# Routing per batch inside the second attention, and two output products per tile

## What was changed

The routing leaves its block and becomes steps inside the units of the attention. When the output of a batch is ready, its four tiles are normalised, turned and multiplied by the gate, the top two are taken, the ranks are counted on from the batch before, and the rows are scattered; steps 5 to 17 counted from the batch's end, in the same queues as the next batch's attention. Since the totals are not known then, each expert has a region of 4096 rows (and 256 behind it), and a block's first row is looked up in a table. The table of rows grows from 9984 to 34816 rows, and it is filled with blanks in 34 pieces. The last batch's scatters and the tables of blocks stay in a small block of their own. X is written out batch by batch, and the experts' buffers `silu` and `gated` lie in X.

The odd groups' values are laid in 32 columns (a column of ones, 15 of zeros, 16 features), so that their result falls on the partitions that the even groups leave empty. Both groups are added into one tile, and the output takes two products instead of four. The parts of Q and K have one set of buffers instead of two.

```diff
-ROWS = NBLK * BLK
+ROWS = NE * T + NE * BLK
-FIRST_UNIT, LAST_UNIT = -16, NUNITS + 5
+FIRST_UNIT, LAST_UNIT = -16, NUNITS + 15

 def bank_m_events(unit):
+    for i in range(2):
+        if step_of(unit, 7 + i) is not None:
+            early.append(("turn", 2 * step_of(unit, 7 + i) + i))
+            late.append(("logits", 2 * step_of(unit, 7 + i) + i))
+    if step_of(unit, 11) is not None:
+        late.append(("ranks", step_of(unit, 11)))

 # first layer, SyncE
-                    sp.dma_start(xs_dram...broadcast_to([P, reps, PER_ZERO * WIDE])).then_inc(z_out, 16)
+                for k in range(PIECES * (t - TPB) // (NT - TPB), PIECES * (t - TPB + 1) // (NT - TPB)) if t >= TPB else ():
+                    sp.dma_start(xs_dram[k * P * PER_ZERO:(k + 1) * P * PER_ZERO].rearrange("(p r) d -> p r d", p=P),
+                                 blank[:, :, :]).then_inc(z_out, 16)

 # values and output, TensorE
-                    mm = pe.matmul(ps_o[32 * j:32 * j + VW, :], V[b % 3][:, kc, 4 * g + j, :], PT[unit % 2][:, j, :],
+                    mm = pe.matmul(ps_o[32 * j:32 * j + (2 * DH if g % 2 else VW), :], V[b % 3][g % 2][:, kc, 4 * (g // 2) + j, :], PT[unit % 2][:, j, :],
-                    for g in range(GROUPS):
-                        pe.matmul(ps_m[:, 0:D], OTn[:, g, q * P:(q + 1) * P], wo[:, g, :], start=(g == 0), stop=False)
+                    for pair in range(PAIRS):
+                        pe.matmul(ps_m[:, 0:D], OTn[:, pair, q * P:(q + 1) * P], wo[:, pair, :], start=(pair == 0), stop=False)
+                elif what == "turn":
+                    for i in range(2):
+                        for c in range(KC):
+                            mm = pe.transpose(ps_m[:, i * D + c * P:i * D + (c + 1) * P], XN[:, 2 * (n % 2) + i, c * P:(c + 1) * P], ident_f[:, :])
+                elif what == "logits":
+                    for i in range(2):
+                        for c in range(KC):
+                            mm = pe.matmul(ps_m[:, i * NE:(i + 1) * NE], xT[:, i, c, :], gw[:, c, :], start=(c == 0), stop=(c == KC - 1))
+                elif what == "ranks":
+                    counts = cnt[:, :, :].rearrange("p t e -> p (t e)")
+                    pe.matmul(ps_m[:, 0:TPB * NE], before_b[:, :], counts, start=True, stop=True)
+                    mm = pe.matmul(ps_m[:, TPB * NE:2 * TPB * NE], ones_b[:, :], counts, start=True, stop=True)

 # dividing by the sums, VectorE
-                dve.tensor_tensor(OTn[:, g % GROUPS, :], OT[:, :], ps_m, ALU.mult).then_inc(m_free, 1)
+                both = OTn[:, g % GROUPS // 2, :]
+                if g % 2 == 0:
+                    dve.tensor_tensor(both, OT[:, :], ps_m, ALU.mult).then_inc(m_free, 1)
+                else:
+                    steps.done(dve.tensor_tensor(OT[:, :], OT[:, :], ps_m, ALU.mult))
+                    steps.wait()
+                    dve.tensor_tensor(both, both, OT[:, :], ALU.add).then_inc(m_free, 1)

 # routing on VectorE, one part in a unit, behind the unit's maxima
+            GATE = {5: gate_stats, 6: gate_normalise, 9: gate_first, 10: gate_second, 11: gate_counts, 12: gate_labels, 13: gate_positions}
+                for step, part in GATE.items():
+                    if step_of(unit, step) is not None:
+                        part(step_of(unit, step))

 # scatters, GpSimd
+                for k in range(TOPK):
+                    for i in range(2):
+                        b = step_of(unit, 14 + 4 * k + i)
+                        if b is not None and b < BATCH - 1:
+                            scatter(b, k, 2 * i)
+                            scatter(b, k, 2 * i + 1)

 # the block between attention and experts
-                for k in range(TOPK):
-                    pool.wait_ge(labelled, k + 1)
-                    for t in range(NT):
-                        pool.indirect_dma_start(out=xs, ... in_=XN[:, t, :], in_offset=None).then_inc(scattered, 16)
+                for k in range(TOPK):
+                    pool.wait_ge(routing.labelled, TOPK * B + k + 1)
+                    for j in range(TPB):
+                        scatter_rows(pool, routing, xs, k, j)

 # experts, SyncE
-                    sp.dma_start(xb[p][:, :, :], xs[bass.ds(j * BLK, BLK), :]...
+                    at = sp.value_load(first_row[0:1, j:j + 1] ..., min_val=0, max_val=ROWS - BLK)
+                    sp.dma_start(xb[p][:, :, :], xs[bass.ds(at, BLK), :]...
```

More of the change, by code:

```diff
@@ L669 @@
 GROUPS = H // 4
+PAIRS = GROUPS // 2
 VW = DH + 1
@@ L745, in bank_m_events, with scatter_rows, relabel, cross_attention @@
     return early, late
-def cross_attention(nc, ctxT, mask, maskT, L1, X, tg, ident_f, stats, mu_rs, kept, ahead):
+def scatter_rows(pool, routing, xs, k, j):
+    pool.indirect_dma_start(out=xs, out_offset=bass.IndirectOffsetOnAxis(ap=routing.pos[:, k, j:j + 1], axis=0),
+                            in_=routing.XN[:, j, :], in_offset=None).then_inc(routing.scattered, 16)
+def relabel(dve, routing, b):
+    dve.wait_ge(routing.scattered, 16 * (2 * TPB * b + TPB))
+    dve.tensor_copy(routing.XN[:, :, D], routing.coef[:, 1, :]).then_inc(routing.labelled, 1)
+def cross_attention(nc, ctxT, mask, maskT, L1, M1, X, tg, ident_f, stats, mu_rs, kept, ahead, routing, xs, out):
     Wq, bq, Wk, bk, Wv, bv, qk_s, qk_b, v_s, v_b, Wo, bo = L1
@@ L777, in cross_attention @@
         full_one, rest_one = sb("full", [P, 4, P]), sb("rest", [P, 4, P])
-        parts = [[sb(f"part{k}{p}", [P, 2, 2, SEQ], BF16) for k in range(3)] for p in range(2)]
+        parts = [sb(f"part{k}", [P, 2, 2, SEQ], BF16) for k in range(3)]
+        XN, pos, coef = routing.XN, routing.pos, routing.coef
+        gw, gb = sb("gw", [P, KC, NE]), sb("gb", [P, NE])
+        xT = sb("xT", [P, 2, KC, P])
+        before_b, ones_b = sb("before_b", [P, P], BF16), sb("ones_b", [P, P], BF16)
+        iota_i, token = sb("iota_i", [P, NE], I32), sb("token", [P, NT], I32)
+        iota_e = sb("iota_e", [P, NE])
+        table = lambda n, d=F32: sb(n, [P, TPB, NE], d)
+        L, lower, key, one1, one2, tmp = table("L"), table("lower"), table("key"), table("one1"), table("one2"), table("tmp")
+        cnt = table("cnt", BF16)
+        prior = sb("prior", [P, TPB + 1, NE])
+        per = lambda n: sb(n, [P, TPB])
+        m1, m2, i1, i2, dm, e2, den, share = (per(n) for n in ("m1", "m2", "i1", "i2", "dm", "e2", "den", "share"))
+        rows_of = sb("rows_of", [P, TOPK, TPB])
         PT = two("PT", [P, 4, SEQ])
@@ L829, in cross_attention @@
                     m_use[e], m_before[e], last = len(m_use), last, e
-                    if e[0] in ("spread", "output"):
+                    if e[0] in ("spread", "output", "logits", "ranks"):
                         m_freed[e] = len(m_freed) + 2
@@ L919, in _ @@
                         spread(b, slice(2, H // 2), spread_in)
+                b = step_of(unit, 6)
+                if b is not None:
+                    sp.wait_ge(m_free, m_freed["output", TPB * b + TPB - 1])
+                    sp.dma_start(out[b].rearrange("(t p) d -> p t d", p=P), X[:, TPB * b:TPB * (b + 1), :]).then_inc(x_out, 16)
+            sp.wait_ge(x_out, 16 * BATCH)
         @block.gpsimd
@@ L972, in low_part, with gate_deviations, scatter @@
                 pool.wait_ge(mid_done, n + 1)
-                wait(pool, spread_in, 16 * READS * (n // TPB - 1))
+                wait(pool, rest_out, 2 * 16 * (n // TPB))
                 pool.tensor_tensor(part_at(n, 2), rest(n), part_at(n, 1), ALU.subtract).then_inc(lo_done, 1)
+            def gate_deviations(b):
+                tiles = slice(TPB * b, TPB * (b + 1))
+                pool.wait_ge(g_stats, b + 1)
+                pool.tensor_tensor(mu_rs[:, 1, tiles], var_eps[:, tiles], half[:, tiles], ALU.pow).then_inc(g_rstd, 1)
+            def scatter(b, k, j):
+                pool.wait_ge(routing.labelled, TOPK * b + k + 1)
+                pool.wait_ge(pos_done, b + 1)
+                scatter_rows(pool, routing, xs, k, j)
             def mask_of_q(b, j):
@@ L1244, in _ @@
                     if k == 3:
+                        for i in range(2):
+                            if step_of(unit, 7 + i) is not None:
+                                copy_turned(2 * step_of(unit, 7 + i) + i)
                         for n in tiles_at(unit - 1):
@@ L1354, in output, with do, gate_tables @@
                 dve.wait_ge(m_free, m_freed["output", t])
-                tile_stats(dve, X, stats, t)
+                steps.done(tile_stats(dve, X, stats, t))
+            def do(ins):
+                steps.done(ins)
+                steps.wait()
+            wide = lambda a: a[:, :].unsqueeze(2).broadcast_to([P, TPB, NE])
+            number = iota_e[:, :].unsqueeze(1).broadcast_to([P, TPB, NE])
+            def gate_tables():
+                dve.wait_ge(tables, 2)
+                do(dve.tensor_copy(iota_e[:, :], iota_i[:, :]))
+                do(dve.tensor_scalar(routing.region[:, :], iota_e[:, :], float(T), None, ALU.mult))
```

(95 more changed lines are left out.)

340 lines of the change are left out of this document (124 added, 216 removed).

## What the kernel has to compute

```python
# second attention: q from layernorm(x), k and v from ctx
scores = where(mask == 0, NEG_INF, einsum('bhqd,bhkd->bhqk', query, key) / sqrt(16))
out = einsum('bhqk,bhkd->bhqd', softmax(scores), value)   # heads joined, 256 features
x = x + tanh(g_xattn[1]) * (out @ Wo + bo)
# experts on h = layernorm(x), 4096 tokens
probs = softmax(h @ gate_w + gate_b)                      # 8 experts
top_w, top_idx = top_k(probs, 2);  top_w = top_w / sum(top_w)
out_e = (silu(h @ w1[e]) * (h @ w3[e])) @ w2[e]
x = x + tanh(g_ffn[1]) * sum over the two experts of top_w * out_e
```

## Where the time went without the edit

| | before |
|---|---|
| time, median of 3 runs | 2252.15 us (2250.95 to 2252.95) |
| the profiled execution's own time | 2248.76 us |
| span of the profiled execution | 2247.0 us |
| busy: TensorE, VectorE, ScalarE, GpSimd | 87%, 70%, 47%, 41% |
| granted clock of TensorE, mean | 0.928 |
| DMA | 245.78 MB, of them 45.76 MB written to HBM |

### Its profile

How to read it: one execution, slowest core, us unless ns; L and a number is a source line. 1 busy time by engine, 2 the same in 40 slices (tenths; PEclk the granted TensorE clock), 3 DMA queues, 4 the chain that set the end, 5 groups by cost and what they waited for, 6 DMA issues and landing times. The chain is left out here.

```text
span 2247.0 us, 35668 instructions
## 1 busy us (share of the span) xinstructions
PE 1944.0 (87%) x12020; PEld 1380.3 (61%) x12086; DVE 1575.9 (70%) x3208; ACT 1060.8 (47%) x2039; POOL 917.3 (41%) x671
## 2 busy tenths in 40 slices
PE   5788898886589999999999997503999999999998
PEld 2566666664223434434344344503999999999998
DVE  7999999994566666666666663612777777777775
ACT  2233443333345565555655552102566555665564
POOL 6988888882533332333333101073222222222222
PEclk8999999998789999999999997556999999999999
DMA  7100000000414134041432402053666666666661
GB/s 282 57 8 10 10 8 11 16 23 23 113 38 113 63 75 115 30 109 41 104 91 49 90 1 76 26 190 103 223 225 222 209 223 230 215 226 224 221 224 58
DMA packets 136412, 245.78 MB, mean 109 GB/s; under 512 B 12955, under 2 KB 90863, under 8 KB 134770
## 3 DMA queue, kind: packets, MB, share of 16 engines
q1 hardware_dynamic: 125164, 218.92, 32.2%
q0 software_dynamic: 10624, 25.26, 3.0%
q10 hardware_dynamic: 518, 0.27, 0.0%
HBM read 201.96 MB, written 45.76 MB: 110 GB/s over the span
## 5 line engine op out<-in xcount | busy, mean ns | idle before, releaser
L1322 DVE CUSTOM_DVE_ANT_0 x_dump<-x_ps,x_bias_q 128x512 bf16<-128x512 f32 x512 | 353.1, 690 | 136.3 <-PE x_ps L1050 123.6
L1203 ACT ACTIVATE x_PT<-x_ps 128x512 f32<-128x512 f32 x512 | 289.9, 601 | 226.8 <-PE x_ps L1065 223.6
L1757 POOL DMA_INDIRECT out_dram<-e_y,e_label x78 | 79.0, 1013 | 366.6 <-DVE e_y L1909 354.7
L1853 ACT ACTIVATE e_silu<-m_ps 128x256 f32<-128x256 f32 x312 | 118.7, 380 | 231.6 <-PE m_ps L1790 231.6
L1050 PE MATMUL x_ps<-x_KS,x_QS 96*128 96x512 bf16 x512 | 199.2, 390 | 11.9 <-DVE x_mx L1322 11.5
L1065 PE MATMUL x_ps<-x_QS,x_KS 98*128 98x512 bf16 x512 | 195.4, 382 | 10.4 <-DMA x_QS<-x_rows 6.0
L1892 DVE TENSOR_TENSOR e_gated<-e_silu,m_ps 128x256 f32<-128x256 f32 x312 | 120.4, 416 | 102.1 <-ACT e_silu L1853 97.6
L1790 PE MATMUL m_ps<-e_x_lo,m_hi 128*128 128x256 f32 x640 | 180.9, 283 | 1.5 <-DVE e_x_lo L1877 1.5
L1790 PE MATMUL m_ps<-e_x_hi,m_lo 128*128 128x256 f32 x640 | 180.9, 283 | 0.0
L1790 PE MATMUL m_ps<-e_x_hi,m_hi 128*128 128x256 f32 x640 | 180.7, 282 | 0.0
L1064 PE MATMUL x_ps<-x_bias_k,x_ident_b 128*128 128x512 bf16 x446 | 170.9, 383 | 11.2 <-DMA x_QS<-x_rows 11.1
(11 more groups left out here) (291 smaller groups left out, 5516.2 us busy)
## 6 DMA issues: line engine op xcount, KB each, us to landing
m_raw<-in_L_ffn_w_dram SPq DMA_DIRECT2D x117, 1024.0 KB, 5.1
parts<-x_part SPq DMA_DIRECT2D x24, 512.0 KB, 3.7
expert_in<-a_blank SPq DMA_DIRECT2D x1, 10062.0 KB, 28.4
e_x<-expert_in SPq DMA_DIRECT2D x39, 258.0 KB, 5.5
next_mask_k<-in_maskT_dram SPq DMA_DIRECT2D x32, 256.0 KB, 2.6
next_mask_q<-in_mask_dram SPq DMA_DIRECT2D x29, 256.0 KB, 2.8
x_KS<-parts SPq DMA_DIRECT2D x16, 384.0 KB, 10.9
x_QS<-parts SPq DMA_DIRECT2D x8, 576.0 KB, 6.5
```

The lines of the kernel that those rows point to most:

```text
L1203: act.activation(PT[unit % 2][:, k, :], ps_st[e % 3], ACT.Exp, scale=DH ** -0.5).then_inc(exp_done, 1)
L1322: dve.tensor_tensor_reduce(out=dump[:, :], in0=ps_max[m % 2], in1=bias_q[b % 2][:, q, :], scale=1.0, scalar=NEG, op0=ALU.add, op1=ALU.max, ...
L1853: act.activation(silu[f % 2][:, :], ps_h[f % 4][:, 0:BLK], ACT.Silu).then_inc(silu_done, 1)
```

## On the chip

Faster: a run takes 4.2% less time than it did.

| | before | after |
|---|---|---|
| time, median of 4 runs each | 2251.55 us | 2156.94 us (2154.44 to 2161.40) |
| ratio | | 0.9582, 95% interval 0.9565 to 0.9600 |
| span of the profiled execution | 2247.0 us | 2154.6 us |
| busy: TensorE, VectorE, ScalarE, GpSimd | 87%, 70%, 47%, 41% | 89%, 74%, 50%, 43% |
| DMA, written to HBM | 45.76 MB | 71.39 MB |

What follows compares the result with a forecast made beforehand. TensorE was taken to bound the second attention, but not the stretch of routing and scattering after it. Shortening that stretch and the last output tiles gives -113 us, waits +14: 2252 - 113 + 14 = 2153 us, range 2130 to 2180.

Steps and rivals of the forecast that it cites:

- The gap falls from 168 to 60 us: Last output tile to experts' first product: 18 us last batch's chain, 7 tables, 24 weights, 11 block change and first rows.
- The last four output tiles give 5 us: End of the attention: two products fewer in each of the last four output tiles save about 5 us.
- The halved output products give 27 us and pay for the routing's own work on TensorE: Attention, TensorE: half of 54.4 us of output products goes, 27 us; routing adds 26 us for seven batches; comes out even.
- Waits add 14 us: Attention: VectorE's small chained operations make TensorE wait for a maximum or bank m, 2 us a batch, 14 us.
- Values in 32 columns cost nothing: Attention's output: wider values cost nothing, as the columns that stream stay the same.
- The zero fill of 35.9 MB instead of 10.3 stays hidden: First layer: the larger zero fill is spread over it and stays hidden, no cost.
- The strongest way to the other side: Attention: TensorE's in-order queue waits out each batch's 18 us routing chain seven times, +126, 2265 us; chance of slower 0.03.

## Review

### Why the prediction was right

The cause of the measured outcome: after the attention, the old kernel spent 168.2 us from its last output tile to the experts' first product, in which TensorE was busy for only 42.1 us. The changed kernel spends 57.6 us there, 110.6 less, because seven of eight batches are routed and scattered while the attention runs. The attention pays for it, ends 16.9 us later (1385.3 to 1402.3), and the experts take 1.2 us longer: -110.6 + 16.9 + 1.2 = -92.5 us, the difference of the two spans to within rounding. The prediction was 2153 us, 2130 to 2180; measured were 2156.9. The mechanism was as forecast; one term was much too large, and smaller errors the other way made up for part of it. Point by point:

- **The gap falls from 168 to 60 us.** Right: 57.6. Each term was near: the last batch's chain 17.5 us (forecast 18), the tables of blocks 6.4 (7), and from there the weights of two blocks, the change of block and the first rows 33.7 (24 and 11). The forecast took the row of 18.04 us for the weights' six issues alone. It is not: in the changed kernel the same row is 17.97 us long, and 14.5 of them are waits of the second block's three loads until VectorE has split the first block's weights out of the same buffers. With the 64 scatters of the old kernel cut to 8, and nothing else changed, the gap was 101.2 us and the time 66 us less. So the 56 scatters at 1.26 us each were the larger share, 67 us, and the moved computing, by difference, 44 us. The weights, loaded only when the experts' order is known and through one set of buffers, are what ends the gap now. Whether a second set, or loading earlier, would shorten it was not tried.
- **The last four output tiles give 5 us.** Mis-sized: from the last maximum to the end of the attention it was 41.1 us before and 38.5 after, 2.6 us less. In the old kernel the granted clock rose within these tiles, from 0.50 (the level of 1.2 GHz) to 1.00 (2.4 GHz): the eight instructions of the output products took 3.78 us in the first two tiles and 1.99 in the last two. In the changed kernel it was at 0.50 for all four, and the last tile's four instructions took 2.07 us. When the clock rises is not fixed by the code alone: in the old kernel with only 8 scatters, whose code is the same up to there, the third tile's eight instructions still took 3.71 us, and only the last tile ran wholly at 1.00.
- **The halved output products give 27 us and pay for the routing's own work on TensorE.** The sign was right, the size was not: the term was read as half of the products' busy time. With the halved output products alone put into the old kernel, the attention ended 20.5 us earlier and the kernel took 2229.1 us, 20.9 less. The 20.5 us hold the last four tiles too, so that 27 + 5 = 32 us were forecast for what measured 20.5; this is the term that was off. The products' busy time in seven batches fell from 54.4 us to 30.2, and TensorE waited 20.9 us instead of 12.4 for ScalarE to copy the values. The routing's own products took 14.7 us for the logits, 8.4 for the turns and 2.5 for the ranks, 25.6 in all, as forecast (26). So TensorE did not come out even but lost some 5 us.
- **Waits add 14 us.** Near in sum. Between the kernel with the halved products alone and the changed kernel, which differ by the routing, the attention's end moved from 1364.9 to 1402.3 us, by 37.4 us, 12 more than the routing's own products; 3.6 of these already lie ahead of the first maximum. The kinds were named rightly but for one: between the same two kernels TensorE waited 7.9 us for ScalarE to copy the turned rows, 5.7 for VectorE's counts, and 6.7 more for maxima (16.6 to 23.3), while its idle time ahead of the scores that need the rows of maxima fell by 12.4. With turns and logits left out in six batches the kernel took 2131.4 us, 23 to 26 less than the changed kernel; with VectorE's top two, counts, labels and positions left out instead 2144.3, 11 to 12 less, of which 6.9 in the attention. So most of the attention's price is TensorE's own small work and the hand-over to ScalarE, not VectorE's chain of small operations.
- **Values in 32 columns cost nothing.** Right for the products: 69.0 us for the 512 of 32 columns, 68.6 for the 512 of 17. But the new layout has a price that the forecast did not name: the values of odd and even groups lie in two tiles, and ScalarE copies them in two operations of about 450 ns instead of one of 562. TensorE waited 20.7 us in 28 waits for that copy, before 12.4 us in 4. All four kernels with the new layout showed 20.7 to 21.0 us, the three with the old one 12.2 to 12.4, whether the routing stood in the attention or not. One tile for both was not tried.
- **The zero fill of 35.9 MB instead of 10.3 stays hidden.** Right as far as the traces show: the first maximum is at 611.3 us before and 612.8 after. Over all kernels it lay at 609.0 to 614.0 us with the large fill and at 609.2 to 611.3 with the small one, so that no cost stands out. It was not tried alone.
- **The strongest way to the other side**, TensorE's in-order queue waiting out each batch's chain of 18 us: it did not happen. Most steps of the chain stand a unit or more behind the one they need; the two that follow in the same unit, logits behind the copy of the turned rows and ranks behind the counts, are the waits of 7.9 and 5.7 us above. In the four quarters of a batch, from one group's sums to the next, the routing cost 3.3, 1.0, 0.9 us and nothing, 5.2 us a batch.

The two parts of the change do not quite add up: routing without the halved products took 2186.3 us, 63.7 less than before, so that the parts are worth 84.6 us apart and 94.6 together, each known to about 4 us. The gap was as short there (55.6 us), but the attention paid 50.8 us for the routing, where it paid 37.4 with the halved products in both kernels. TensorE waited 9.4 us more for maxima than after the whole change, and one small operation of VectorE took 8.8 us more over the kernel. That the one makes the other is not shown.

### What to carry to other kernels

Where a stage must wait for a result of the whole one before, look at which of its steps need the whole and which only a part: here only the order of the blocks needed all tokens, and giving each expert a region of its own removed the last reason to hold 56 scatters back. Price such work in a bound stage by the bounding engine's own small operations plus each hand-over it must wait for in its queue; the operations of an engine with idle time cost much less than their sum (24 us of VectorE's busy time left out gave 6.9 us of the attention back). And half of an operation's busy time is not what halving it gives back: of 54.4 us of products 24.2 went, and part of that was lost again to a copy that the new layout had split in two. Read the length of the stretch, and ask what else the new layout makes an engine do. A row that spans several DMA issues is a stretch too: look for what the later issues waited for before you take it for the price of issuing.

### What the runs showed of the hardware

A small VectorE operation was held up by a GpSimd operation. In the kernel with the routing alone, in five batches in a row, this stood in the timeline (start us, us, engine, line, operation):

```profile
1036.68 0.17 DVE L1441 TENSOR_SCALAR x_mp<-x_mx 128x16 bf16<-128x16 f32 x1
1036.82 1.15 POOL L1031 TENSOR_TENSOR x_part<-x_rest,x_part 128x512 bf16<-128x512 f32 x1 [2.14 <-ACT x_part L1293]
1036.88 1.12 DVE L1443 SCALAR_TENSOR_TENSOR x_mp<-x_mx,x_mp 128x16 bf16<-128x16 f32 x1
...
1037.93 0.68 DVE L1431 CUSTOM_DVE_ANT_0 x_dump<-x_ps,x_bias_q 128x512 bf16<-128x512 f32 x1
```

The operation of 128x16 elements with two inputs in SBUF began 0.06 us after GpSimd's and ended with it, after 1.12 us instead of 0.18. The Trainium skill, page "SBUF — State Buffer", section "Who interferes with whom", says that a VectorE instruction with two SBUF inputs contends with a GpSimd instruction that reads SBUF, and that the order of issue decides who blocks; the trace agrees, 1.12 us where it takes 0.18 alone. Ten of the 32 operations were held up, to 1.01 to 1.13 us, each begun 0.06 to 0.22 us after this GpSimd operation; the other 22 took 0.18, among them some that began while a scatter or another small operation of GpSimd was running. In the kernel after, all 32 took 180 ns in the mean: where the two met, VectorE's began 0.08 to 0.16 us before GpSimd's. Some 9 us of VectorE's time hung on that alignment, which nobody had set. What it cost the kernel, and whether moving GpSimd's operation would give it back, was not tried.

In the old kernel's block an indirect scatter of 128 rows cost GpSimd 0.96 us and 0.30 us more before the next, 1.26 us each; three of the 64, while the weights were being loaded, took 2.1 to 2.8 us. Beside the attention most took 0.97 to 1.08 us, and in a pair 1.36 to 1.40 us passed from one to the next.
